# Pacing the select matmuls of a graph network kernel by other engines

### What does this kernel compute?

```python
# first layer, for each edge (row, col)
h = relu(x[row] @ W1[:d] + x[col] @ W1[d:] + b1)
mask = sigmoid(h @ W2 + b2)[:, 0]
seg_sum = segment_sum(mask, row)
w = mask / (seg_sum[row] + 1e-09)
agg = segment_sum(w[:, None] * x[col], row)
out_emb = where((deg > 0)[:, None], 0.5 * x + 0.5 * agg, x)
return relu(out_emb @ Wl + bl)
# second layer, four times
agg = segment_max(x[src], dst)
agg = where(isneginf(agg), 0.0, agg)
h = relu(agg @ W + b + x @ R)
```

### Which lines change?

In attention POOL increments a semaphore after each third gather, and PE's select n waits until the gathers have come as far as the share of 430 that belongs to select n - 3. In the max layers ScalarE makes one copy of 1856 elements on one partition for each select; each copy waits for the one before it, and PE's select waits until as many copies less three are done. ScalarE's other work in these layers is put between the copies, at fixed select numbers, where before it stood in a plain sequence.

```diff
--- before.py
+++ after.py
@@ -1061,6 +1061,10 @@
         A_PLACES, A_LANDED = ring_places(TILES, A_RING, A_FLOWS), landed_counts(TILES, A_FLOWS)
         WEIGHED_AT = tuple(reduced_at(u, A_LAG) for u in range(TILES))
         VALUED_AT = tuple(at + 3 if at + 3 < SELECTS else AT_END for at in WEIGHED_AT)
+
+        GATHERS = 3
+        PACE_LAG = 3
+        PACED = tuple(max(0, CAP_ALL * (n - PACE_LAG) // SELECTS // GATHERS) for n in range(SELECTS))
         TURN_AT = (5, 10)
         COLS, A_HIDDEN = 4, 5
         WIDTH = P // COLS
@@ -1124,6 +1128,7 @@
             landed = [sem(f"a_landed{f}") for f in range(A_FLOWS)]
             rows_did = sem("a_rows_did")
             cells_did = sem("a_cells_did")
+            gathers_begun = sem("a_gathers_begun")
             logit_made = sem("a_logit_made")
             weight_made = sem("a_weight_made")
             value_made = sem("a_value_made")
@@ -1204,6 +1209,8 @@
                         pool.indirect_dma_start(ring[:, at + j, :], None, table_a,
                                                 bass.IndirectOffsetOnAxis(near[:, u, j:j + 1], 0)
                                                 ).then_inc(landed[u % A_FLOWS], 16)
+                        if (FIRST[u] + j) % GATHERS == GATHERS - 1:
+                            pool.sem_inc(gathers_begun, 1)
 
                 def store_tile(u):
                     pool.wait_ge(value_made, u + 1)
@@ -1318,6 +1325,8 @@
                     if a == 0 and s % CHUNK == 0:
                         pe.wait_ge(parts_made, 3 * (s // CHUNK + 1))
                     pe.wait_ge(choice_made, n + 1)
+                    if PACED[n]:
+                        pe.wait_ge(gathers_begun, PACED[n])
                     if n >= 2:
                         pe.wait_ge(taken, n - 1)
                     for part in range(3):
@@ -1856,6 +1865,8 @@
         OWN_AT = (TILES - 10, TILES - 6)
         FAR_TILES = 4
         FAR_AT = TILES + 3
+        PACE = 1856
+        PACE_LEAD = 3
 
 
         PLACES, LANDED = ring_places(LAYERS * TILES, RING, FLOWS), landed_counts(LAYERS * TILES, FLOWS)
@@ -1908,6 +1919,7 @@
             far_tile = sb("c_far_tile", [1, 1], I32)
             pairs = sb("c_pairs", [P, 2, D])
             best = sb("c_best", [P, D])
+            pace = sb("c_pace", [1, PACE], BF16)
             w = [sb(f"c_w{m}", [P, D]) for m in range(2)]
             r = [sb(f"c_r{m}", [P, D]) for m in range(2)]
             b = [sb(f"c_b{m}", [P, 1]) for m in range(2)]
@@ -1928,6 +1940,7 @@
             rest_made = sem("c_rest_made")
             parts_made = sem("c_parts_made")
             selected = sem("c_selected")
+            paced = sem("c_paced")
             taken = sem("c_taken")
             merged = sem("c_merged")
             landed = [sem(f"c_landed{f}") for f in range(FLOWS)]
@@ -2115,25 +2128,28 @@
                 for layer in range(LAYERS):
                     for m in range(3):
                         convert(layer, 0, m)
-                    for n in range(TILES):
+                    for n in range(SELECTS):
                         c, m = n // CHUNK + 1, n % CHUNK
                         if c < CHUNKS_OF and m in (0, 2, 4):
                             convert(layer, c, m // 2)
-                    for a in range(RANGES):
-                        if layer == 0:
-                            copy_own(2 * a)
-                            copy_own(2 * a + 1)
-                        if a < RANGES - 1:
-                            for half in HALVES:
-                                activate(layer, a, *half)
-                            if layer < LAYERS - 1:
-                                for half in HALVES:
-                                    copy_back(layer, a, *half)
-                        else:
-                            for half in HALVES:
-                                activate(layer, a, *half)
+                        if layer == 0 and n % TILES - 1 in OWN_AT:
+                            copy_own(2 * (n // TILES) + OWN_AT.index(n % TILES - 1))
+                        for a in range(RANGES - 1):
+                            if n == STAGED_AT[a] + 2 * STEP + 1:
+                                activate(layer, a, *HALVES[0])
+                            if n == STAGED_AT[a] + 3 * STEP + 1:
+                                activate(layer, a, *HALVES[1])
                                 if layer < LAYERS - 1:
-                                    copy_back(layer, a, *half)
+                                    copy_back(layer, a, *HALVES[0])
+                            if n == STAGED_AT[a] + 4 * STEP + 1 and layer < LAYERS - 1:
+                                copy_back(layer, a, *HALVES[1])
+                        if layer or n:
+                            act.wait_ge(paced, layer * SELECTS + n)
+                        act.copy(pace[0:1, :], bc(ones[0:1, 0:1], [1, PACE])).then_inc(paced, 1)
+                    for half in HALVES:
+                        activate(layer, RANGES - 1, *half)
+                        if layer < LAYERS - 1:
+                            copy_back(layer, RANGES - 1, *half)
 
             @block.tensor
             def _(pe):
@@ -2157,6 +2173,8 @@
                     if s % CHUNK == 0:
                         pe.wait_ge(choice_loaded[e], (m // 3 + 1) * 16)
 
+                    if no >= PACE_LEAD:
+                        pe.wait_ge(paced, no - PACE_LEAD + 1)
                     if no >= 3:
                         pe.wait_ge(taken, no - 2)
                     for part in range(3):
```

### What does the profiler show before the change?

How to read it: one execution, slowest core, us unless ns; L and a number is a source line. 1 busy time by engine, 2 the same in 40 slices (tenths; PEclk the granted TensorE clock), 3 DMA queues, 4 the chain that set the end, 5 groups by cost and what they waited for, 6 DMA issues and landing times.

```text
span 6923.4 us, 51665 instructions
## 1 busy us (share of the span) xinstructions
PE 3914.8 (57%) x16577; PEld 1819.7 (26%) x16577; DVE 4018.7 (58%) x6785; ACT 858.6 (12%) x2421; POOL 3244.9 (47%) x3300
## 2 busy tenths in 40 slices
PE   6631265544545598996465564565654564555565
PEld 5411121111111244442222222222222232222232
DVE  7799275544645588885454455454554554554454
ACT  0000000000000566763000001000010000000000
POOL 0300456665666334334455545555446455445544
PEclk9999577767777899997777777787777787777787
DMA  6468443322332799997222223222232222322222
GB/s 251 171 250 329 127 129 107 112 87 87 113 94 91 153 184 197 196 184 150 87 85 85 84 78 92 79 86 79 81 84 78 81 88 73 94 77 81 84 88 60
DMA packets 367939, 820.12 MB, mean 118 GB/s; under 512 B 101885, under 2 KB 222547, under 8 KB 367491
## 3 DMA queue, kind: packets, MB, share of 16 engines
q0 software_dynamic: 145712, 329.41, 21.7%
q1 hardware_dynamic: 172564, 408.70, 17.1%
q10 hardware_dynamic: 49392, 78.70, 3.9%
HBM read 579.98 MB, written 236.57 MB: 118 GB/s over the span
## 4 chain that ended last, share of the span: by engine, by line
PE 21%; another core or an unknown queue 19%; issue 7%; DVE 5%; POOL 0%; DMA 0%; ACT 0%; DVEq 0%; POOLq 0%
PE c_wide L2164 19%; DVE c_even L2252 1%; DVE c_ring L2276 1%; DVE c_odd L2252 1%; PE c_product L2196 1%; PE c_product L2197 1%; DVE c_source L2239 0%; PE c_turned L2208 0%; PE c_turned L2185 0%; POOL table L2049 0%; DVE c_best_t L2259 0%; DVE c_even L2249 0%; DMA c_source<-table 0%; DVE c_staged L2281 0%
## 5 line engine op out<-in xcount | busy, mean ns | idle before, releaser
L2164 PE MATMUL c_wide<-c_choice,c_parts 128*128 128x512 fp8e4 (+1 forms) x8232 | 1894.1, 389 | 1611.4 <-remote 624.1
L2038 POOL DMA_INDIRECT c_ring<-table,near x1720 | 1653.2, 961 | 978.5 <-issue 524.6
L2164 PEld LDWEIGHTS c_wide<-c_choice,c_parts 128*128 128x128 bf16 x8232 | 832.3, 105 | 2646.9 <-issue 1552.3
L2252 DVE TENSOR_TENSOR c_even<-c_even,c_wide 128x896 f32<-128x896 f32 x672 | 728.3, 1084 | 833.7 <-remote 597.9
L2252 DVE TENSOR_TENSOR c_odd<-c_odd,c_wide 128x896 f32<-128x896 f32 x644 | 698.0, 1084 | 776.7 <-remote 549.2
L1325 PE MATMUL a_wide<-a_choice,a_parts 128*128 128x512 fp8e4 (+1 forms) x2058 | 509.9, 396 | 565.9 <-DVE a_hidden L1411 319.1
L1411 DVE TENSOR_TENSOR a_hidden<-a_wide,a_minus_bt 128x896 f32<-128x896 f32 x343 | 372.5, 1086 | 629.5 <-remote 463.3
L1204 POOL DMA_INDIRECT a_ring<-table_a,near x430 | 464.8, 1081 | 470.7 <-DVE a_value L1472 300.0
L1733 PE MATMUL b_agg<-b_mass,b_h_row 128*128 128x512 f32 (+1 forms) x1372 | 597.5, 573 | 135.5 <-DMA b_mass<-masks 134.9
L1694 ACT ACTIVATE b_mass<-b_onehot,mask_r 128x128 f32<-128x128 bf16 x2058 | 625.5, 388 | 260.9 <-DVE b_onehot L1756 260.3
L1672 POOL DMA_DIRECT2D b_mass<-masks x343 | 296.7, 865 | 543.9 <-ACT b_mass L1694 505.4
(11 more groups left out here) (284 smaller groups left out, 3289.2 us busy)
## 6 DMA issues: line engine op xcount, KB each, us to landing
masks<-n_zeros SPq DMA_DIRECT2D x196, 784.0 KB, 20.5
b_mass<-masks POOLq DMA_DIRECT2D x343, 448.0 KB
c_choice<-chosen SPq DMA_DIRECT2D x196, 784.0 KB
a_pick_row<-picks ACTq DMA_DIRECT2D x343, 224.0 KB
chosen<-a_choice SPq DMA_DIRECT2D x49, 784.0 KB
c_ring<-table,near POOLq DMA_INDIRECT x1720
c_source<-table SPq DMA_DIRECT2D x28, 448.0 KB
a_ring<-table_a,near POOLq DMA_INDIRECT x430
```

The source lines that it names most:

```text
L2038: pool.indirect_dma_start(ring[:, at + j, :], None, table1[layer % 2], bass.IndirectOffsetOnAxis(near[:, u, j:j + 1], 0)).then_inc(landed[ ...
L2164: last = pe.matmul(wide[q][:, lo_c:hi_c], parts[:, s, part, :], choice[e][:, s % CHUNK, lo_c:hi_c], start=(part == 0), stop=(part == 2))
L2252: dve.tensor_tensor(side[:, :], side[:, :], found, ALU.max).then_inc(taken, 1)
```

### How long did it take before?

| what | value |
|---|---|
| median of 3 runs | 6901.62 us |
| time of the profiled execution | 6925.15 us |
| its span | 6923.4 us |
| mean granted TensorE clock | 0.793 |
| PE busy, share of the span | 3914.8 us, 57% |
| DVE busy | 4018.7 us, 58% |
| POOL busy | 3244.9 us, 47% |
| ACT busy | 858.6 us, 12% |
| first and last select of attention | 817.9 and 2236.4 us |
| first and last select of the max layers | 3270.3 and 6890.4 us |

### Faster or slower?

The edit cost 0.76% of the run time.

The change made the kernel 0.8% slower: 6951.4 us median (6917.96 to 7006.64, 28 runs) against 6902.86 us (6860.83 to 6954.65, 28 runs), ratio 1.0076, 95% interval 1.0055 to 1.0097. The medians are 48.5 us apart. Counted by a limit of 2%, the time is the same. The profiled execution of after took 6905.62 us, less than any of its 28 timed runs, so its trace serves for what the engines do and not for the small difference of the totals.

A forecast was written before the change was run, and what follows sets the result against it. No engine was taken as full; stalls stretched the max layers' selects to 2.64 us. Pacing at 1.8 us could save up to 1100 us, some 40% was taken: 6901.6 - 420, about 6480 us, range 5850 to 7200 us.

The forecast's parts named there:

- No engine is full and the work comes in bursts: Max layers: 42 matmuls in 10 us at clock 1.00, then six at clock 0.50 while POOL issues nine gathers.
- A select's six matmuls take 6 x 389 ns, 2.33 us, of its 2.64 us: Max layers: each of 1372 selects lasts 2.64 us, its six matmuls 2.33 us at the mixed clock; PE idle 1611 us.
- ScalarE's copy of 1856 elements takes about 1.8 us: Max layers: the pacing copy's time, estimated from 478 ns for 384 columns and 936 ns for 896.
- Steadier selects would remove some 40% of a possible 1100 us: Max layers: at 1.8 us a select, a layer takes 617 us without stalls; 420 us of up to 1100 us is taken.
- the stretch that the prediction chose: Attention: PE and POOL side by side, 49 matmuls in 10 us with eight issues of POOL.
- ScalarE runs ahead in a stall: Max layers: a copy waits only for the copy before it, so the burst after a stall is not held back.
- Attention's pacing counts for nothing: Attention: the wait on POOL's gathers binds only where POOL is behind, counted as nothing.
- The other side: Max layers: POOL's long runs cause the stalls; pacing adds 0.5 us for about 800 selects, ending at 7300 us; slower 0.34.

### Why was the prediction wrong?

The prediction was 6480 us, 420 us faster, with a chance of 0.6 for faster and 0.06 for the same time. Measured were 6951.4 us, slower by 0.8%, which is the same time within 2%. The range of 5850 to 7200 us held it, but that range spans a gain of 15% and a loss of 4%; the gain that was forecast isn't there.

**The main cause of the measured outcome:** the selects of the max layers are stalled by POOL's runs of gathers, whether the selects come at their own rate or at one in 1.74 us, so this pacing can't free them. With 49 gathers a layer in place of 430 the kernel took 5323.9 us and a select 1.48 us in place of 2.64; with all 430 gathers sent to rows that nobody reads and nobody waits for, it took 7251.99 us, and from the third 10 us of a POOL run on 0.7 to 1.5 selects passed in 10 us. Pacing left the stalls: 118 stretches of 10 us with 13 matmuls or fewer in place of 132 (127 in a second trace with the same max layers), and 2.57 selects in the second 10 us of a POOL run in place of 2.59. What it added is small: with the max layers' pacing alone the kernel was 1.4% slower, with copies of 64 elements and the same waits 0.6%.

Point by point:

- *No engine is full and the work comes in bursts, with few matmuls where POOL issues nine gathers in 10 us.* This held.
- *A select's six matmuls take 6 x 389 ns, 2.33 us, of its 2.64 us.* This reading is wrong: the matmuls of a select overlap, and their 1894.1 us of busy time are 1.38 us for each of the 1372 selects. So almost half of a select's time is stall, and with few gathers a select took 1.48 us in all. The sum of the forecast didn't use the 2.33 us.
- *ScalarE's copy of 1856 elements takes about 1.8 us.* It took 1.736 us.
- *Steadier selects would remove some 40% of a possible 1100 us.* This step failed, and with it the whole gain of 420 us. It rested on attention, where PE and POOL ran side by side at 49 matmuls in 10 us, and took that for an effect of the slower rate. In the max layers of after, paced at 1.74 us, the first 10 us of a POOL run let through 5.6 selects (6.5 before) and the second 2.6, as before. Removing the bursts also from the recoveries, by a copy that waits for the select as well, took 6975 us, no better. And attention does stall in the trace of before, 80 us after the stretch that the prediction chose: takes of attention wait 23.0 and 14.4 us there, and of its 142 stretches of 10 us from 820 us on 46 have 13 matmuls or fewer. It does last longer into a POOL run there (39 matmuls in the second 10 us against 16 in the max layers), and why is open.
- *ScalarE runs ahead in a stall, so the pace is lost there.* True, ScalarE was 9.8 us busy of each 10 in a stall; but it was not why the change failed, as the 6975 us with a copy that can't run ahead show.
- *Attention's pacing counts for nothing.* Alone it took 1.0035 times as long as before, at the edge of the noise, so no gain was missed here.
- *The other side: the stalls come from POOL's long runs whatever PE does, and pacing ends at 7300 us by 0.5 us for each of 800 selects.* The cause was the right one and the size was not. The selects were indeed held back: stretches with 45 matmuls or more fell from 89 to 66, those with 28 to 44 rose from 81 to 117. Against that, the third and later 10 us of a POOL run, where about one select passes in 10 us, fell from 71 to 54; 17 such stretches less are 170 us, an estimate. That this is what cancels the cost is argued from single traces and not shown. The slower rate need not be the reason for the fall either, as there were 53 with copies of 64 elements too, which set no rate.

Two stretches of attention in the trace of before (PE, PEld, DVE, ACT, POOL busy with counts, granted clock, DMA share, GB/s), stalled while POOL issues:

```profile
1810.00:1820.00 10.00, 0.00 (x0) 0.00 (x0) 0.60 (x1) 0.00 (x0) 7.64 (x8) 0.50 0.02 0
...
1830.00:1840.00 10.00, 2.40 (x6) 0.72 (x6) 4.43 (x4) 0.00 (x0) 7.86 (x8) 0.50 0.02 0
```

The granted clock fell from 0.96 to 0.50 in the stall of after and came back behind it; at 0.50 six matmuls took 2.42 us, so the clock alone leaves room for four selects in 10 us where one passed. The Trainium skill, TensorE: Matmul & The Clock Gate, "What's actually happening", puts the clock down to how busy PE has been, which fits: the low clock follows the stall and isn't its cause.

The Trainium skill, SBUF — State Buffer, "Who interferes with whom", says that a DMA never contends with a compute engine and that PE waits on nobody there. With gathers that nobody waited for, VectorE waited some 15 us at a time for selects while POOL issued; the measurement decides, and whatever makes them late, at these ports or elsewhere, the rule can't be used to rule POOL out in this kernel.

### What carries over to other kernels?

Before pacing an engine that comes in bursts, find what stalls it between them: leave the suspected partner's work out, and then put it back with nobody waiting for it. If the stall comes back with the second, it is no queue or buffer between them that runs dry, and here no pace on the victim helped. What did was fewer issues of the partner (5323.9 us, with work left out); shorter runs of issues are the next thing to try, and no run here tried them. A pace that leaves stalls in place moves the name of the wait and costs its own waits. And before a stage is taken as the model of steady work, look at more than one stretch of it.

### What did the runs show of the hardware?

- While POOL issues indirect DMAs back to back, 0.94 us each with 0.30 us between, PE's selects slow down step by step: 6.5, 2.6, 1.2 and 0.7 selects in the first, second, third and fourth 10 us of a run. They come back after POOL's last issue, at about 10 us in the run of 70 issues (POOL's last one ends at 4451.3 us, PE goes on at 4461.5). It is not the volume: of before's third and later stretches of a run the middle half moved 52 to 53 GB/s, while two stretches at full speed with few gathers moved 93 and 96 GB/s, and attention had a stretch without a matmul and with eight issues of POOL at 0 GB/s. Whether POOL's building of descriptors or the small packets do it, no run here tells.
- A matmul's end in a trace is modelled. In a stall six matmuls are drawn as 2.42 us, and the take of their result followed 36 us after the drawn end, in a kernel where no gather can hold it; such waits carry the name "remote". The Trainium skill, Perfetto Trace Analysis, "Summary: the profiler window per engine type", says the same of TensorE's ends: they are estimated.
- In a stall PE's signals come late and then together: two selects were signalled 0.08 us apart, and in the trace of before three within 0.15 us, where one takes 1.1 us at the densest pace seen. So a part of the lateness is that of the signal; whether the array or the reading of its operands is late as well isn't shown.
- ScalarE's copy on a single partition costs by its length: 1736 ns for 1856 elements, 242 ns for 64.
